# Side products of the cross layers' heads and tails spread over four PSUM banks

### What does this kernel compute?

```python
xz = einsum('bhwc,ec->bhwe', x, in_proj_weight);  xin, z = split(xz, 2)
xs = stack of xin in 4 orders                        # u of each direction
x_dbl = einsum('bkdl,kcd->bkcl', xs, x_proj_weight)  # dt, B and C rows
delta = softplus(einsum(dts, dt_projs_weight) + dt_projs_bias)
h = exp(delta * A) * h + delta * B * u;  y = sum_n h * C + u * D    # scan over 1024 positions
y = layernorm(sum of the 4 directions) * silu(z)
x = x + y @ out_proj_weight.T
```

### What does the change do?

In the head and the tail, product number k (in the order of issue) goes into bank k mod 4 of a list: the side bank, the two banks of the B row, and the first bank of the work area. A product then waits until all but the last three products before it have been read out, in place of all of them; the bc products still wait for all. The readers on ScalarE and VectorE read from the same bank of the list. The tail's filler moves from the B row's first bank to the work area's second bank. In the turns nothing changes: there `bank_of` gives the side bank and the wait is as before.

```diff
+        banks = [side_ps[:, :], row_ps[:, 0:HALF], row_ps[:, HALF:L], work_ps[:, 0:HALF]]
+
+        def bank_of(turn, key, i):
+
+            if isinstance(turn, (Head, Tail)):
+                return banks[turn.order(key, i) % len(banks)]
+            return banks[0]
...
-                pe.wait_ge(side_free, n + 1)
+                to, lead = bank_of(turn, key, i), 0
+                if kind != "bc" and isinstance(turn, (Head, Tail)):
+                    lead = min(len(banks) - 1, turn.order(key, i))
+                pe.wait_ge(side_free, n + 1 - lead)
...
-                        m = nc.tensor.matmul(side_ps[0:rows, :], part[0], part[1], **flags)
+                        m = nc.tensor.matmul(to[0:rows, :], part[0], part[1], **flags)
...
-                keep_busy(row_ps[:, 0:HALF], FILL_AFTER.get((key, i), FILL))
+                keep_busy(work_ps[:, HALF:L], FILL_AFTER.get((key, i), FILL))
...
+                ps = bank_of(turn, key, i)
...
-                    nc.scalar.activation(e_of[j][:, s], side_ps[:, :], ACT.Abs, bias=bias).then_inc(sp_abs, 1)
-                    ins = nc.scalar.activation(delta[:, j, s], side_ps[:, :], ACT.Relu, bias=bias)
+                    nc.scalar.activation(e_of[j][:, s], ps[:, :], ACT.Abs, bias=bias).then_inc(sp_abs, 1)
+                    ins = nc.scalar.activation(delta[:, j, s], ps[:, :], ACT.Relu, bias=bias)
...
-                    nc.vector.tensor_tensor(sq_b[0:C, s], sq_a[0:C, s], side_ps[0:C, :], ALU.mult).then_inc(side_free, 1)
+                    nc.vector.tensor_tensor(sq_b[0:C, s], sq_a[0:C, s], ps[0:C, :], ALU.mult).then_inc(side_free, 1)
```

More of the change, by code:

```diff
@@ L504, in cross_scan_layer, with order @@
             sides = HEAD_SIDES
+            def order(self, key, i):
+                return [(k, h) for _, k, h in HEAD_SIDES].index((key, i))
             def use(self, key, i):
-                return [(k, h) for _, k, h in HEAD_SIDES].index((key, i))
+                return self.order(key, i)
         class Tail:
@@ L513, in cross_scan_layer, with order @@
             base = bank.base(B, 0, False)
+            def order(self, key, i):
+                return [(k, h) for _, k, h in TAIL_SIDES].index((key, i))
             def use(self, key, i):
-                return self.base + [(k, h) for _, k, h in TAIL_SIDES].index((key, i))
+                return self.base + self.order(key, i)
+        banks = [side_ps[:, :], row_ps[:, 0:HALF], row_ps[:, HALF:L], work_ps[:, 0:HALF]]
[3 more added lines that the diff above has]
+            return banks[0]
         def over_turns(eng, turn):
@@ L665, in side @@
                         for h, (lhs, rhs) in enumerate(part):
-                            m = nc.tensor.matmul(side_ps[quarter(h), :], lhs, rhs, skip_group_check=True, **flags)
+                            m = nc.tensor.matmul(to[quarter(h), :], lhs, rhs, skip_group_check=True, **flags)
                     else:
-                        m = nc.tensor.matmul(side_ps[0:rows, :], part[0], part[1], **flags)
+                        m = nc.tensor.matmul(to[0:rows, :], part[0], part[1], **flags)
                 m.then_inc(side_ready, 1)
@@ L740, in take @@
                     if turn.next_order == 0:
-                        ins = nc.scalar.copy(u[:, j, s], side_ps[:, :])
+                        ins = nc.scalar.copy(u[:, j, s], ps[:, :])
                     else:
                         turned = u[:, j, :].rearrange("p (w h) -> p h w", h=H)[:, i * (H // 2):(i + 1) * (H // 2), :]
-                        ins = nc.scalar.copy(turned, side_ps[:, :].rearrange("p (h w) -> p h w", w=W))
+                        ins = nc.scalar.copy(turned, ps[:, :].rearrange("p (h w) -> p h w", w=W))
                 elif kind == "bc":
@@ L747, in take @@
                         act.wait_ge(bc_stored, turn.next * 16 * DIRS)
-                    ins = nc.scalar.copy(dbl[:, s], side_ps[:, :])
+                    ins = nc.scalar.copy(dbl[:, s], ps[:, :])
                 elif kind == "dt":
@@ L758, in take @@
                         act.wait_ge(sp_du, 2 * (turn.next * NJ + j) + i + 1 - NJ)
-                    ins = nc.scalar.copy(delta[:, j, s], side_ps[:, :])
+                    ins = nc.scalar.copy(delta[:, j, s], ps[:, :])
                     if i == 1:
@@ L766, in take @@
                     if j == 0:
-                        ins = nc.scalar.copy(gate_a[:, s], side_ps[:, :])
+                        ins = nc.scalar.copy(gate_a[:, s], ps[:, :])
                     else:
-                        ins = nc.scalar.copy(gate_b[quarter(i), 0:HALF], side_ps[0:BLK, :])
+                        ins = nc.scalar.copy(gate_b[quarter(i), 0:HALF], ps[0:BLK, :])
                 elif kind == "cent":
@@ L773, in take @@
                     act.wait_ge(gated, 3 * turn.done_image + 2 * j + i + 1)
-                    ins = nc.scalar.activation((sq_a, sq_b)[j][:, s], side_ps[:, :], ACT.Square)
+                    ins = nc.scalar.activation((sq_a, sq_b)[j][:, s], ps[:, :], ACT.Square)
                 else:
-                    ins = nc.scalar.activation(sq_a[:, s], side_ps[:, :], ACT.Ln, bias=eps_col[:, :])
+                    ins = nc.scalar.activation(sq_a[:, s], ps[:, :], ACT.Ln, bias=eps_col[:, :])
                 ins.then_inc(side_free, 1)
@@ L969, in finish_side @@
                 use, s = turn.use(key, i), slice(i * HALF, (i + 1) * HALF)
-                done = turn.done_image
+                done, ps = turn.done_image, bank_of(turn, key, i)
                 if kind == "sum" and i == 0:
@@ L975, in finish_side @@
                 if kind == "sum":
-                    nc.vector.tensor_tensor(du[j][:, s], side_ps[:, :], u[:, j, s], ALU.mult).then_inc(sp_du, 1)
+                    nc.vector.tensor_tensor(du[j][:, s], ps[:, :], u[:, j, s], ALU.mult).then_inc(sp_du, 1)
                     return
@@ L979, in finish_side @@
                     gate = (gate_a, gate_b)[j]
-                    nc.vector.tensor_tensor(gate[:, s], gate[:, s], side_ps[:, :], ALU.mult).then_inc(gated, 1)
+                    nc.vector.tensor_tensor(gate[:, s], gate[:, s], ps[:, :], ALU.mult).then_inc(gated, 1)
                 elif kind == "shift":
                     xs = x_cm[:, bass.ts(done, L)][:, s]
-                    nc.vector.tensor_tensor(xs, xs, side_ps[0:C, :], ALU.add).then_inc(side_free, 1)
+                    nc.vector.tensor_tensor(xs, xs, ps[0:C, :], ALU.add).then_inc(side_free, 1)
                 else:
                     dve.wait_ge(rooted, done + 1)
-                    nc.vector.tensor_tensor(sq_b[0:C, s], sq_a[0:C, s], side_ps[0:C, :], ALU.mult).then_inc(side_free, 1)
+                    nc.vector.tensor_tensor(sq_b[0:C, s], sq_a[0:C, s], ps[0:C, :], ALU.mult).then_inc(side_free, 1)
             def gap(turn, j):
```

### What does the profiler show before the change?

One profiled execution on the slowest core, in us unless ns is written; L12 is line 12 of the kernel. 1 busy time (PEld: TensorE's weight loads), 2 busy tenths in 40 slices (PEclk: granted clock), 3 DMA queues, 4 the chain that ended last, 5 costly groups with the idle time before them and its releaser, 6 DMA issues. The chain is left out here.

```text
span 3554.1 us, 27486 instructions
## 1 busy us (share of the span) xinstructions
PE 2451.9 (69%) x5948; PEld 618.1 (17%) x5948; DVE 3031.2 (85%) x1958; ACT 2049.0 (58%) x2262; POOL 2788.5 (78%) x1188
## 2 busy tenths in 40 slices
PE   5767676677677667335677776766776777768776
PEld 2111111111121111111111112111111111111111
DVE  1899999999999998685989841999999999999995
ACT  3566665757565665304656524657575656666564
POOL 0899999989998999003666622999899989999995
PEclk9787888879788878657788778778897888788788
DMA  2655556654755465103442402566537555655663
GB/s 49 160 138 145 140 136 157 153 131 116 180 132 142 124 155 127 30 0 90 120 106 80 119 11 68 145 161 149 141 111 178 140 136 125 159 136 136 148 152 91
DMA packets 140881, 437.19 MB, mean 123 GB/s; under 512 B 33909, under 2 KB 34619, under 8 KB 140395
## 3 DMA queue, kind: packets, MB, share of 16 engines
q1 hardware_dynamic: 140714, 435.58, 50.4%
HBM read 307.56 MB, written 6.82 MB: 88 GB/s over the span
## 5 line engine op out<-in xcount | busy, mean ns | idle before, releaser
L910 POOL TENSOR_TENSOR L_read<-L_state,L_c_rows 128x1024 f32<-128x1024 f32 x768 | 1818.7, 2387 | 115.9 <-DVE L_state L1028 70.5
L696 PE MATMUL L_y_ps<-L_read,L_fold 128*64 128x512 f32 x3072 | 990.5, 743 | 467.7 <-POOL L_read L910 467.5
L897 POOL TENSOR_TENSOR L_state<-L_du,L_b_rows 128x1024 f32<-128x1024 f32 x256 | 603.7, 2358 | 27.4 <-POOL L_read L910 4.1
L1028 DVE TENSOR_TENSOR_SCAN L_state<-L_decay,L_work_ps 128x1024 f32<-128x1024 f32 x256 | 585.3, 2286 | 27.7 <-DVE L_work_ps L1007 4.0
L843 ACT ACTIVATE L_decay<-L_delta,L_a_neg 128x1024 f32<-128x1024 f32 x512 | 584.1, 1141 | 16.1 <-DVE L_state L1028 9.2
L1028 DVE TENSOR_TENSOR_SCAN L_state<-L_decay,L_row_ps 128x1024 f32<-128x1024 f32 x256 | 585.4, 2287 | 8.8
L1028 DVE TENSOR_TENSOR_SCAN L_state<-L_work_ps,L_state 128x1024 f32<-128x1024 f32 x256 | 581.4, 2271 | 13.4 <-POOL L_state L897 8.2
L843 ACT ACTIVATE L_work_ps<-L_delta,L_a_neg 128x1024 f32<-128x1024 f32 x256 | 285.8, 1116 | 460.1 <-DVE L_state L1028 459.1
L1007 DVE TENSOR_TENSOR L_work_ps<-L_du,L_row_ps 128x1024 f32<-128x1024 f32 x256 | 314.3, 1228 | 196.2 <-issue 145.7
L696 PEld LDWEIGHTS L_y_ps<-L_read,L_fold 128*64 128x64 f32 x3072 | 183.4, 154 | 1214.7 <-POOL L_read L910 901.6
L1558 POOL TENSOR_TENSOR L_read<-L_state,L_c_rows 128x1024 f32<-128x1024 f32 x96 | 237.6, 2475 | 164.7 <-DVE L_state L1664 138.8
(11 more groups left out here) (326 smaller groups left out, 2933.5 us busy)
## 6 DMA issues: line engine op xcount, KB each, us to landing
L_b_rows<-L_bc_dram SPq DMA_DIRECT2D x580, 256.0 KB, 4.2
L_c_rows<-L_bc_dram SPq DMA_DIRECT2D x580, 256.0 KB, 4.0
L_delta<-L_delta SPq DMA_DIRECT2D x204, 256.0 KB, 5.2
L_du<-L_du SPq DMA_DIRECT2D x140, 256.0 KB, 5.6
L_du<-L_u SPq DMA_DIRECT2D x64, 256.0 KB, 6.0
L_bc_dram<-L_dbl SPq DMA_DIRECT2D x40, 128.0 KB, 3.4
L_delta<-L_delta_a SPq DMA_DIRECT2D x16, 256.0 KB, 4.4
L_du<-L_du_a SPq DMA_DIRECT2D x16, 256.0 KB, 5.0
```

Of the source, the lines that this page charges most:

```text
L696: m = nc.tensor.matmul(y_to(c, o, i), fold[:, :], y_half(t, o, i), start=first, stop=last, skip_group_check=True)
L897: nc.gpsimd.tensor_tensor(state[:, last, :], du2[:, d * NBLK + last, :], b_rows[:, g % 2, :], ALU.mult).then_inc(injected_c, 1)
L910: nc.gpsimd.tensor_tensor(read[:, t % READS, :], state[:, t % STATES, :], c_rows[:, g % 2, :], ALU.mult).then_inc(multiplied, 1)
L1028: nc.vector.tensor_tensor_scan(state[:, c, way], by[:, way], fed[:, way], 0.0, ALU.mult, ALU.add).then_inc(scanned, 1)
```

### What were the times without the change?

| what | value |
| --- | --- |
| time, median of 3 runs | 3565.45 us |
| the profiled execution: its own time / its span | 3555.9 us / 3554.1 us |
| VectorE busy | 3031.2 us (85%) |
| GpSimd busy | 2788.5 us (78%) |
| TensorE matmul busy | 2451.9 us (69%) |
| ScalarE busy | 2049.0 us (58%) |
| TensorE's mean granted clock | 0.814 |
| chain that ended last: side products on line 668 | 3% of the span |

### What did the forecast say?

In heads and tails, where no tiles run, the chain of side products was taken to set the time. Savings of 5.5 us a head and 3.2 a tail, over two cross layers, made 17.4 us: 3548 us, range 3541 to 3555.

### Did it help?

Change in run time: -0.44%.

The changed kernel took 3549.31 us (median of 5 runs, 3542.69 to 3555.87) against 3564.91 us before: a ratio of 0.9956, 95% interval 0.9943 to 0.9969, so 15.6 us less (11 to 20). Compared a second time it stood at 0.9967 (0.9952 to 0.9983), 3547.77 us against 3558.69. It is faster, and the time lies in the forecast range; but the changed kernel's runs spread over 13 us, so the medians alone don't say what the change is worth to a microsecond.

What follows compares the result with a forecast made beforehand.

Steps and rivals of the forecast that it cites:

- The dt stretch: Six dt products in each head: period falls from 2.54 us to some 1.8 us, saving about 3.5 us over five periods.
- u and bc at the start: First products of each head: u already paced by product and filler, bc keeps its wait, so nothing saved.
- the 8.24 us for which the first sum waits on the softplus: Head, before the first sum product: 8.24 us of idle TensorE that the change leaves.
- The tails: Cent and out products of each tail stop waiting for readouts: about 3.2 us saved a tail.
- The head's sum products: Head, behind the softplus: about 2 us saved, from a later sum's wait and the u and sum products between.
- a later sum waits for a copy: Head, behind the first sum: the 0.77 us wait for the previous half's copy and start-up latency go, near 1.2 us.
- the u and sum products between: Head, behind the softplus: these products give perhaps 1 us.
- the chance that denser work would leave TensorE at its low clock: Heads' dt stretch: periods of about 3.9 us lose 7 us a head, time about 3574 us; slower was given 0.02.
- the term for the heads: Head of each cross layer: about 5.5 us saved, from the dt stretch and the products behind the softplus.

### Why was the prediction right, and where one step of it failed?

**The cause.** The time went down, from 3564.91 to 3549.31 us in the first comparison and from 3558.69 to 3547.77 in the second, because TensorE no longer waits, in the heads and tails of the two cross layers, for one bank to be read out before it starts the next product. In the traces the heads are 1.89 us (layer 0, called the first head below) and 2.48 us (layer 3, the second) shorter and the tails 3.13 us each: 10.6 us together. With the products spread over the four banks but the full wait kept, heads and tails lasted as before to within 0.1 us, so it is the wait, not the banks by themselves. The Trainium skill's page "PSUM — Partial Sum Buffer", section "Summary: rules for kernel authors", says to aim a matmul at a different bank while PSUM is being read; the trace shows the two at once: a dt product starts at 52.83 us into the side bank while ScalarE reads the work bank from 52.76 to 53.44.

**The dt stretch: right, a little too small.** The prediction put a period of 1.8 us in place of 2.54, still TensorE's, and 3.5 us for five periods (its own terms make 3.7). It became 1.72 us, product and filler end to end, and saved 12.73 - 8.60 = 4.13 us in each head. It also held that u and bc at the start would give nothing and that the 8.24 us for which the first sum waits on the softplus would stay; that idle is 8.24 us in both traces.

**The tails: right.** Forecast 3.2 us each, measured 3.13. The cent products start every 3.05 us in place of 3.72 in the first tail, and the last out product is under way before the first is taken.

**The head's sum products: the step that failed.** Behind the softplus the prediction put a saving of about 2 us a head: some 1.2 us where a later sum waits for a copy, and 1 us for the u and sum products between. With the dt stretch that made 5.5 us a head. It gave little to the chance that denser work would leave TensorE at its low clock. Measured was a loss behind the softplus, of 1.2 us in the first head and 1.9 in the second, and the heads gave 1.89 and 2.48 us. (The sum products come in three groups of channels, 0 to 2, each of two halves.) By steps, in us saved between the first traces before and after, counted from readout to readout on ScalarE (the first row from the head's start), to 0.01 us:

| step of the head | forecast | first head | second head |
| --- | --- | --- | --- |
| u products at the start | 0 | -1.07 | 0.21 |
| dt products | 3.5 | 4.13 | 4.13 |
| first sum, behind the softplus | 0 | -0.80 | -0.42 |
| u and sum products behind it | 1 | 0.09 | 0.35 |
| first half of group 1 | 0 | -1.59 | -2.64 |
| second halves of groups 1 and 2 | 1.2 | 1.00 + 0.14 | 0.70 + 0.14 |

The waits that it named did go: the second half of group 1 came 1.00 and 0.70 us sooner after the first. But the first sum product of group 1, after the same idle of 2.81 us, took 2.07 and 2.08 us in place of 1.12, at a granted clock of 0.50 (1.2 GHz, the lower of two levels; 1.00 is 2.4 GHz). The first sum of all started at the low clock before the change too (2.08 us), and stayed there longer after it: its third product took 1.91 and 1.49 us in place of 1.11 and 1.07. These two losses and the slow u products of the first head are 3.5 us in the first head and 3.1 in the second, and with them added back the heads would have given 5.4 and 5.5. The low clock was thus foreseen, but in the wrong place: the dt stretch itself ran at a granted clock of 1.00 in both heads, and the low clock came behind the idle that follows. Its price was too high as well: low-clock products start 1.71 us apart in the trace (69.98 and 71.69), so a dt product and its filler would take 3.4 us, not 3.9, and five periods would lose 4.4 us a head, not 7.

It is the clock and not another wait. With filler matmuls added into TensorE's idle (eight more after the last dt product, three more after the last u product) the kernel took 3538.82 us against 3560.66 for the kernel before. The first sum products of groups 0 and 1 took 1.12 and 1.13 us, the granted clock of their stretches was 1.00 in place of 0.70 and 0.72, and the heads were 4.5 and 5.1 us shorter than the changed kernel's. About 1.8 us of that in each head is gain over the kernel before, whose first sum ran at the low clock too.

The loss cannot all be laid to the change. The u products' 1.07 us is partly chance: with the head issued as before (only the tails changed), one first head began with the same slow second u product (1.91 us against 1.48 and 1.22 in two traces of the kernel before), and in a second trace of the changed kernel the u products lost only 0.12 us. With its first sum product of group 1 at the low clock as well, that head issued as before lasted 4 us longer than the kernel before's. The Trainium skill's page "TensorE: Matmul & The Clock Gate", section "What's actually happening", calls the low clock the default that activity lifts, and says that the number of slow matmuls at a start varies from run to run; these three durations agree. The granted-clock row reads 1.00 at the start of the first head, so the level there is read from the durations alone: the first u product takes 2.04 us in the kernel before, as in the second head, where the row reads 0.50.

**The total.** 17.4 us were forecast, and 15.6 (11 to 20) and 10.9 us were measured in two comparisons, where the stretches give 10.6. The turns and middle layers, which the change doesn't touch, lasted between 3320.7 and 3333.9 us in eight traces, without order by kernel: 3323.2 and 3329.0 for the kernel before, 3333.9 and 3325.7 for the changed one. That spread of 13.2 us is larger than the 10.6 us of the stretches. That the first median came within 1.3 us of the forecast 3548 us is therefore luck in part: the term for the heads was 3.6 and 3.0 us too large, and 5 us of the measured 15.6 belong to no changed stretch. By the stretches alone the time would be 3554.3 us (3564.91 - 10.6), near the upper end of the range of 3541 to 3555. What stays open: with the tails alone changed the median fell by 12.3 us (8 to 18), where the tails are worth 6.3; no trace shows a stretch to which the other 2 us or more would belong. In all six comparisons of a kernel with the change or a part of it (four of them with the same 21 runs of the kernel before) the median fell by more than heads and tails give, by 0.3 to 6.0 us, so a small gain in the unchanged stretches is neither shown nor excluded.

### What carries over to other kernels?

A round trip through one PSUM bank costs the reader's time plus the wait on both sides at every product, here 2.54 us a period. More banks, here four, with a wait that lags take it out, and what remains is the longer of the two engines, here TensorE with its own filler at 1.72 us. Work that is packed closer leaves TensorE's idle where another engine sets the pace, so look at the granted clock of the first matmuls behind each such idle, before and after; here filler put there was worth 9.6 us more in the two heads. Where the gain is a few tenths of a per cent, add it up from the changed stretches in the traces, and take a second trace of each kernel before reading anything from the span.

### What did the hardware show that was not expected?

The same idle ahead of the same product left TensorE at either level. After 2.81 us of idle the first sum product of group 1 took 2.07 or 2.08 us in all six heads with the shorter wait and no added filler, and 1.12 or 1.13 us in seven of the eight heads with the full wait. The length of the last idle alone does not tell the level, and the shorter wait alone doesn't either, as the one head with the full wait shows.

What did go with it, in all fourteen of these heads, is how long TensorE stayed at the low clock behind the idle before, the 8.24 us ahead of the first sum. Where the third product of the first sum took 1.02 to 1.12 us, group 1 started at the high level (seven heads); where it took 1.49 to 1.91 us, group 1 started at the low one (the six with the shorter wait, and with 1.63 us the one with the full wait). The products and fillers between the two idles are the same in all. Whether the first causes the second, or both follow from when the idles fall, no run here tells. With more filler in both idles neither occurred: both first sum products took 1.12 or 1.13 us in both heads.
